# Layer 0 attention: separate queries and keys of 64 rows, two query tiles scored in the two row halves of the array

## What was changed

The key weights are loaded twice side by side, so that the key projection `kT` carries the 64 key rows in both halves of the partitions. The queries of the odd tiles are projected to partitions 0 to 63 and those of the even tiles to 64 to 127, in two column halves of the array, scaled by ScalarE into `qT`. Scores are made by pairs of tiles (1 and 0, 3 and 2): each tile contracts over 64 rows, in its own row half of the array. The folded product `wqk` goes. The second pair stands behind the value projection; the score products of tile 2 (ahead of the projections) and tile 3 (behind `up(i, 0)`) go from their old places.

```diff
-                dve.tensor_copy(wv[:, :], pY[:, 0:D])
-                dve.tensor_scalar(wqk[:, :], pY[:, D:2 * D], -float(KD) ** -0.5, None, ALU.mult).then_inc(products_kept.sem, 1)
+                dve.tensor_copy(wv[:, :], pY[:, 0:D]).then_inc(products_kept.sem, 1)
...
+        rows_of_tile = lambda t: slice(0, KD) if t % 2 else slice(KD, 2 * KD)
+        by_parity = lambda z, odd: z.rearrange("p (t two q) -> p two t q", two=2, q=P)[:, odd, :, :]
...
                     if front:
+                        act.wait_ge(*k_ready.at(i, 1))
+                        act.copy(kT[:, i % 2, :], pG[:, :]).then_inc(k_kept.sem, 1)
                         act.wait_ge(*q_ready.at(i, 1))
-                        act.copy(qT[:, i % 2, :], pG[:, :]).then_inc(q_kept.sem, 1)
+                        act.activation(qT[:, i % 2, :, :].rearrange("p t q -> p (t q)"), pY[:, 0:2 * P], ACT.Copy, scale=-float(KD) ** -0.5).then_inc(q_kept.sem, 1)
...
-                def scores(i, t):
-                    if t >= 2:
-                        pe.wait_ge(*exp_made.at(i, t - 1))
-                    elif i:
-                        pe.wait_ge(*exp_made.at(i - 1, t + 3))
-                    n = (t + 1) * P
-                    pe.matmul(pS[:, t % 2, 0:n], qT[:, i % 2, t * P:n], xnT[:, i % 2, 0:n], start=True, stop=True)
-                    pe.matmul(pS[:, t % 2, t * P:n], identb[:, :], maskb[:, :], start=False, stop=True,
-                              skip_group_check=True).then_inc(scored.sem, 1)
+                def scores(i, pair):
+                    if i or pair:
+                        pe.wait_ge(*exp_made.at(i, 2 * pair))
+                    for t in (2 * pair + 1, 2 * pair):
+                        half_of = rows_of_tile(t)
+                        pe.matmul(pS[:, t % 2, 0:(t + 1) * P], qT[half_of, i % 2, t // 2, :], kT[half_of, i % 2, 0:(t + 1) * P], start=True, stop=True,
+                                  tile_position=(half_of.start, 0))
+                    for t in (2 * pair, 2 * pair + 1):
+                        pe.matmul(pS[:, t % 2, t * P:(t + 1) * P], identb[:, :], maskb[:, :], start=False, stop=True,
+                                  skip_group_check=True).then_inc(scored.sem, 1)
+
+                def keys_and_queries(i):
+                    pe.wait_ge(*xT_kept.at(i, 1))
+                    if i:
+                        pe.wait_ge(*gate_made.at(i - 1, HC))
+                    if i >= 2:
+                        pe.wait_ge(*s_made.at(i - 2, 1))
+                    pe.matmul(pG[:, :], wkk[:, :], xnT[:, i % 2, :], start=True, stop=True).then_inc(k_ready.sem, 1)
+                    for odd in (1, 0):
+                        half_of = rows_of_tile(odd)
+                        last = pe.matmul(pY[half_of, 0:2 * P].rearrange("p (t q) -> p t q", t=2), wq[:, :], by_parity(xnT[:, i % 2, :], odd), start=True, stop=True,
+                                         tile_position=(0, half_of.start))
+                    last.then_inc(q_ready.sem, 1)
...
                         down(a, 0)
                         scores(a, 0)
-                        scores(a, 1)
...
                     if attends:
                         down(a, 1)
-                        scores(a, 2)
                     if front:
-                        pe.wait_ge(*xT_kept.at(i, 1))
-                        if i:
-                            pe.wait_ge(*gate_made.at(i - 1, HC))
-                        pe.matmul(pG[:, :], wqk[:, :], xnT[:, i % 2, :], start=True, stop=True).then_inc(q_ready.sem, 1)
+                        keys_and_queries(i)
                     if attends:
                         turn(a, 0)
                     if front:
                         for t in range(NT):
                             last = pe.matmul(pU[:, t * P:(t + 1) * P], xnT[:, i % 2, t * P:(t + 1) * P], wv[:, :], start=True, stop=True)
                         last.then_inc(v_ready.sem, 1)
+                    if front and attends:
+                        scores(a, 1)
                     if attends:
                         turn(a, 1)
                     if r == B:
                         query_products(0)
+                        scores(a, 1)
                     if front:
                         gate(i, 0)
                         up(i, 0)
-                    if attends:
-                        scores(a, 3)
                     if front:
                         gate(i, 1)
```

More of the change, by code:

```diff
@@ L215, in layers_0_and_1 @@
         ident, maskb, identb = m.sb("ident", [P, P]), m.sb("maskb", [P, P], BF16), m.sb("identb", [P, P], BF16)
-        wqT, wkT, wqk = m.sb("wqT", [KD, P]), m.sb("wkT", [KD, P]), m.sb("wqk", [P, P])
+        wq, wkk = m.sb("wq", [P, KD]), m.sb("wkk", [P, 2 * KD])
         wv1T, wv2, wv = m.sb("wv1T", [KD, P]), m.sb("wv2", [KD, P]), m.sb("wv", [P, P])
@@ L226, in layers_0_and_1 @@
         xn, projected = m.sb("xn", [P, 2, NT, D]), m.sb("projected", [P, 4, S])
-        xnT, qT = projected[:, 0:2, :], projected[:, 2:4, :]
+        xnT, kT = projected[:, 0:2, :], projected[:, 2:4, :]
         v = m.sb("v", [P, 2, NT, D])
@@ L261, in layers_0_and_1 @@
         q_all = m.sb("q_all", [P, S, H])
+        qT = q_all[:, :, :].rearrange("p t h -> p (t h)")[:, 0:4 * P].rearrange("p (i t q) -> p i t q", i=2, t=2)
         top, total1, inv1 = [m.sb(n, [P, 2, GROUP]) for n in ("top", "total1", "inv1")]
@@ L276, in layers_0_and_1 @@
         xT_ready, xT_kept = per("xT_ready", 1), per("xT_kept", 1)
+        k_ready, k_kept = per("k_ready", 1), per("k_kept", 1)
         q_ready, q_kept, v_ready, v_kept = per("q_ready", 1), per("q_kept", 1), per("v_ready", 1), per("v_kept", 1)
@@ L328, in layers_0_and_1 @@
         group = lambda z: z.rearrange("p (b j) -> p b j", b=GROUP)
-        first_weights = [(wqT[:, :], w["L0_wqT"]), (wkT[:, :], w["L0_wkT"]), (wv1T[:, :], w["L0_wv1T"]), (wv2[:, :], w["L0_attn_w_v2"]),
+        first_weights = [(wq[:, :], w["L0_attn_w_q"]), (wkk[:, :], w["L0_wkk"]), (wv1T[:, :], w["L0_wv1T"]), (wv2[:, :], w["L0_attn_w_v2"]),
                          (ident[:, :], w["ident"])]
@@ L1013, in attend @@
                         pe.wait_ge(*s_made.at(i - 1, 1))
+                    if t == 0 and i + 1 < B:
+                        pe.wait_ge(*q_kept.at(i + 1, 1))
                     for u in range(t + 1):
@@ L1024, in gate @@
                     else:
-                        pe.wait_ge(*q_kept.at(i, 1))
+                        pe.wait_ge(*k_kept.at(i, 1))
                     pe.matmul(pG[:, :], wg[:, c * P:(c + 1) * P], xnT[:, i % 2, :], start=True, stop=True).then_inc(gate_ready.sem, 1)
@@ L1121, in _ @@
                 pe.wait_ge(first_loaded, 16 * len(first_weights))
-                pe.matmul(pY[:, 0:D], wv1T[:, :], wv2[:, :], start=True, stop=True)
-                pe.matmul(pY[:, D:2 * D], wqT[:, :], wkT[:, :], start=True, stop=True).then_inc(products_ready.sem, 1)
+                pe.matmul(pY[:, 0:D], wv1T[:, :], wv2[:, :], start=True, stop=True).then_inc(products_ready.sem, 1)
                 turn_x(0)
@@ L2456, in host_arrays @@
     pad = lambda z: np.concatenate([z, np.zeros((HID4P - HID4, D), z.dtype)])
-    keep("L0_attn_w_v2")
-    out["L0_wqT"], out["L0_wkT"] = t(a["L0_attn_w_q"]), t(a["L0_attn_w_k"])
+    keep("L0_attn_w_q", "L0_attn_w_v2")
+    out["L0_wkk"] = np.ascontiguousarray(np.concatenate([a["L0_attn_w_k"]] * 2, axis=1))
     out["L0_wv1T"] = t(a["L0_attn_w_v1"])
```

## The computation

```python
xn = _layernorm(x, axis=-1)
s = _L0_attn_ref(xn, L0_attn_w_q, L0_attn_w_k, L0_attn_w_v1, L0_attn_w_v2)   # causal softmax(q k^T / sqrt(64)) v
g = _silu(_L0_ffn_ref(xn, L0_ffn_w_gate, L0_ffn_w_up, L0_ffn_w_down))
x = x + s * g
# q = xn @ w_q  (128 -> 64), k = xn @ w_k (128 -> 64), v = xn @ w_v1 @ w_v2
```

## The kernel as it stood

| what | value |
|---|---|
| median time of 3 runs | 486.63 us (482.26 to 524.04) |
| span of the profiled execution (no time of its own is given beside it) | 477.4 us |
| spans of the eight cores | 471.8 to 477.4 us |
| mean granted TensorE clock, by core | 0.964 to 0.980 |
| TensorE matmul busy | 416.6 us (87%) |
| TensorE weight load busy | 298.8 us (63%) |
| VectorE busy | 321.1 us (67%) |
| ScalarE busy | 263.7 us (55%) |
| layer 0 score products, without masks | 22.1 us busy, 64 instructions |

### Its profile

One profiled execution on the slowest core, in us unless ns is written; L12 is line 12 of the kernel. 1 busy time (PEld: TensorE's weight loads), 2 busy tenths in 40 slices (PEclk: granted clock), 3 DMA queues, 4 the chain that ended last, 5 costly groups with the idle time before them and its releaser, 6 DMA issues. The chain is left out here.

```text
span 477.4 us, 8553 instructions; the slowest of 8 cores (471.8 to 477.4 us)
## 1 busy us (share of the span) xinstructions
PE 416.6 (87%) x2933; PEld 298.8 (63%) x2958; DVE 321.1 (67%) x806; ACT 263.7 (55%) x663; POOL 75.0 (16%) x146
## 2 busy tenths in 40 slices
PE   3899999999999978998766778888969999999984
PEld 2376657766769647997544656666744567777543
DVE  1579898999884655588594879897344667672117
ACT  3356757766666375666242777888622532225770
POOL 2113343244213102131261000000000000000000
PEclk9999999999999999899899788999977999999999
DMA  5976000000000073000158999999578660000000
GB/s 118 262 177 177 23 22 3 22 24 1 23 23 22 25 198 112 0 1 1 23 158 196 274 242 275 278 280 254 136 225 288 162 89 1 1 1 6 1 0 23
DMA packets 66905, 49.54 MB, mean 104 GB/s; under 512 B 7271, under 2 KB 62619, under 8 KB 66715
## 3 DMA queue, kind: packets, MB, share of 16 engines
q1 hardware_dynamic: 65294, 46.62, 36.8%
q0 software_dynamic: 704, 1.59, 1.5%
q10 hardware_dynamic: 864, 0.79, 0.6%
HBM read 30.81 MB, written 18.09 MB: 102 GB/s over the span
## 5 line engine op out<-in xcount | busy, mean ns | idle before, releaser
L1766 ACT ACTIVATE c_prob<-c_pS,c_low 128x128 f32<-128x128 f32 (+1 forms) x64 | 34.9, 546 | 16.1 <-DVE c_low L1670 16.1
L2277 ACT ACTIVATE d_hid<-d_pX 128x512 f32<-128x512 f32 x32 | 18.9, 599 | 43.8 <-PE d_pX L2347 43.8
L1880 PE MATMUL c_pT<-c_ident,c_prob 128*128 128x128 f32 x160 | 31.3, 297 | 7.9 <-ACT c_probT L1773 4.0
L2347 PE MATMUL d_pX<-d_xnT,wup 128*128 128x512 f32 x64 | 31.7, 608 | 1.0 <-ACT d_hid L2277 1.0
L2358 PE MATMUL d_pX<-d_wdown,d_hid 128*128 128x128 f32 x224 | 29.6, 279 | 0.0
L1026 PE MATMUL a_pG<-a_projected,a_wg 128*128 128x512 f32 x48 | 26.4, 633 | 3.2 <-DVE a_act_in L532 3.1
L2358 PEld LDWEIGHTS d_pX<-d_wdown,d_hid 128*128 128x128 f32 x224 | 27.0, 192 | 1.9 <-issue 1.0
L2296 ACT ACTIVATE d_probT<-d_pX 128x512 f32<-128x512 f32 (+1 forms) x48 | 20.9, 565 | 8.4 <-PE d_pX L2391 5.0
L757 ACT ACTIVATE a_prob<-a_pS,a_low 128x128 f32<-128x128 f32 (+3 forms) x32 | 16.9, 527 | 15.4 <-DVE a_low L544 15.4
L1033 PE MATMUL a_pU<-a_projected,a_wu 128*128 128x512 f32 x48 | 25.1, 604 | 0.1
L2200 DVE TENSOR_REDUCE d_low<-d_pY 128x1 f32<-128x256 f32 (+3 forms) x42 | 19.6, 486 | 7.6 <-PE d_pY L2335 7.5
(11 more groups left out here) (452 smaller groups left out, 1118.9 us busy)
## 6 DMA issues: line engine op xcount, KB each, us to landing
band_dram<-c_prob SPq DMA_DIRECT2D x32, 192.0 KB, 4.3
c_rel<-rel_dram SPq DMA_DIRECT2D x26, 192.0 KB, 4.8
rel_dram<-c_by_place SPq DMA_DIRECT2D x16, 256.0 KB, 4.7
c_band<-band_dram SPq DMA_DIRECT2D x16, 256.0 KB, 4.8
x_all<-x SPq DMA_DIRECT2D x8, 256.0 KB, 5.7
rel_dram<-a_beside SPq DMA_DIRECT2D x8, 256.0 KB, 4.0
ln_rows<-a_ln SPq DMA_DIRECT2D x8, 256.0 KB, 2.3
wup<-L_upT SPq DMA_DIRECT2D x8, 256.0 KB, 6.6
```

The source lines that it names most:

```text
L1766: act.activation(prob[:, h % 3, at_prob(n):at_prob(n) + k_of(n)], pS[:, n % SB, 0:k_of(n)], ACT.Exp, bias=low[:, n:n + 1], scale=-1.0, acc ...
L1880: last = pe.transpose(pT[:, bank_of["item", n], u * P:(u + 1) * P], prob[:, n // NT % 3, at_prob(n) + u * P:at_prob(n) + (u + 1) * P], ide ...
L2277: act.activation(hid[:, e % 2, c, :], up_bank(n), ACT.Gelu).then_inc(hid_made.sem, 1)
L2347: pe.matmul(up_bank(n), wup[:, e, c * P:(c + 1) * P], xnT[:, :], start=True, stop=True).then_inc(up_ready.sem, 1)
```

## Timing with the edit

Run time went up by 1.6%.

The changed kernel is slower: 492.51 us against 484.44 us (medians of 4 runs each), ratio 1.0163 with a 95% interval of 1.0118 to 1.0209. In a second comparison it took 489.89 us against 482.83 us, ratio 1.0147 (1.0102 to 1.0191). The profiled execution took 489.71 us, with a span of 487.9 us on its slowest core.

The account below looks back on a forecast made before the run. TensorE was taken to pace layer 0, VectorE close behind. Saving 0.43 us a slot, 3.4 over eight, partly lost to a longer gap before gate(1), left 1 to 2 us of gain: 485.0 us, between 478.5 and 491.5.

Parts of the forecast that it names:

- That TensorE saves 0.43 us a slot: Layer 0: overlapping row halves save 0.86 us a slot, the new query product costs 0.43; net 3.4 us over eight.
- That the gap ahead of the second gate product grows by 0.2 to 0.4 us in most rounds: Layer 0, between up product and gate(1): moving the 512-column score product ahead lengthens TensorE's idle 0.67 us by 0.2 to 0.4.
- That VectorE caps the gain: Layer 0 rounds: less than a tenth can be gained before VectorE takes over; where it sets gate(1), nothing arrives.
- That TensorE need not wait long for the extra copy on ScalarE: Layer 0: ScalarE gets one more 256-column copy, about 0.47 us, for which TensorE need not wait long.
- TensorE sets the pace: Layer 0's steady rounds: TensorE is busy 11.21 and 11.50 of 11.50 us, VectorE 11.19 and 10.66.
- The rival named in the prediction: Layer 0: no overlap, query product 0.86 us, lost filler up to 0.86; 14 us, 500.4 us; slower by over 2%: 0.07.

## Review

### Why the prediction was wrong

The forecast was 485.0 us, a gain of 1 to 2 us in layer 0 on a median of 486.6, in a range of 478.5 to 491.5 us; the kernel took 492.5 us against 484.4 (489.9 against 482.8 in a second comparison). The main cause of the slowdown is in layer 0: in round 1 TensorE gets to the first gate product 1.28 us later than before, the second gate product, which hangs on it, begins 1.08 us later, and the work from the first to the last down product of the layer takes 132.5 us instead of 128.6. Of these 3.9 us, 2.6 come from the score product that was moved ahead of the first gate product, and 1.3 from the split array with its query product, which the forecast had counted as a saving of 3.4 us.

**That TensorE saves 0.43 us a slot: the step that failed. Its mechanism, that a score pair costs its wider tile, was right, and the term was mis-sized to the wrong sign.** The halves do overlap fully. A pair of 256 and 128 columns took 0.63 us, one of 512 and 384 took 1.05 us, exactly what the wider tile alone took in the split array when the two were kept apart. But each visit to the split array adds 0.15 to 0.2 us to the product: 512 columns took 0.86 us on the whole array and 1.05 us on a half. There are three visits in a slot, two for score pairs and one for the queries. The score products fell from 2.21 to 1.68 us, a saving of 0.53 and not 0.86 us; the new query product cost 0.59 and not 0.43 us; and the whole-array work beside the visits stretches as well, by 0.3 us in all (the value projection from 0.89 to 0.99 us). Together the halves delay the first gate product by about 0.35 us a round instead of bringing it forward by 0.43. The row of layer 3 that was read for the overlap held some of this price: eight passes of 512 columns in four column groups took 1.00 us, where two such passes take 0.86 us on the whole array.

The Trainium skill, TensorEngine Tiling (Array Packing), Key Properties, says that changing the tiling mode drains the TensorE. The nearly constant 0.15 to 0.2 us at every width agrees with that. The same page of the Trainium skill gives up to two times for a dimension of at most 64 (Theoretical Speedup). In this trace a pair does run in the time of its wider tile, and the short visits give much of that back.

**That the gap ahead of the second gate product grows by 0.2 to 0.4 us in most rounds: right in its mean size.** With only the score product of 512 columns moved ahead, and nothing else of the change, the stretch from the first to the last down product grew from 128.6 to 131.2 us and the total by 0.47% (0.24% to 0.71%). That is 0.37 us a round, but unevenly: 0.92, 0.40, 0.77 and 0.52 us in rounds 1, 4, 5 and 7 of the seven, nothing in the others. The moved 0.86 us delay the first gate product, and from there a chain runs: first gate product, tanh on ScalarE, gating on VectorE, second gate product, at best 2.43 us. In its old place the score product lay inside this chain and cost almost nothing: in round 1 the chain took 2.64 us with it. With the query projection of the kernel before issued twice a round, 0.9 us of work added ahead of the first gate product and none moved, the stretch grew by nearly the same, 2.5 us. Putting other TensorE work into the gap of the changed kernel brought only 1.7 us back (130.8 us), and in rounds 1, 4 and 5 nothing: there TensorE waited for VectorE's chain a little later instead.

**That VectorE caps the gain: borne out, though for more rounds than was read.** The rows behind "TensorE sets the pace" were of rounds 4 and 5. In rounds 2 and 3 TensorE waited for VectorE already before the change (0.89 and 0.67 us ahead of the second gate product), and these two rounds did not change by more than 0.03 us on core 0, while rounds 1 and 5 lost 1.27 and 1.12 us.

**That TensorE need not wait long for the extra copy on ScalarE: right.** The copy of 256 columns was put at 0.47 us and took 0.40 us; in round 1 it ended 1.9 us before the first gate product.

**What the forecast had no term for: the clock behind layer 0.** Clock lost is a core's span times one minus its mean granted clock. Compared on one chip, the changed kernel lost 2.8 us more of it in the mean of the cores (17.9 against 15.1 us), which with 4.4 us of work makes its 7.2 us. A pure delay of 1.8 or 3.6 us at the end of layer 0 lost no more clock than the kernel before on its chip (18.9 and 19.1 against 19.1 us), and the moved score product alone lost none; the query projection issued twice in every round lost 1.7 us. Why some versions lose clock behind layer 0 and others do not stays open.

The rival named in the prediction was that the halves do not overlap, and that the lost filler, the score product between the up and the second gate product, costs its full 0.86 us a slot, 14 us in all. Its first half was wrong: the halves overlap. Its second half was right in kind, at 2.6 us instead of 6.9.

### What to carry to other kernels

Price a split of the array by visits: the overlap was complete, but every visit to the split array added 0.15 to 0.2 us to its product here, and up to 0.1 us to the work ahead of it, so by these numbers a split pays only where many or wide products run in one visit. And before moving work, ask which product heads the chain through the other engines: 0.86 us moved ahead of it lengthened four of seven rounds by 0.4 to 0.9 us, with TensorE's total work unchanged.

### What the runs showed of the hardware

Two row halves overlap fully in float32, where every product is two passes: 0.63 us for 256 and 128 columns together, 0.63 us for the 256 alone.

The granted clock can fall where the record shows TensorE busy without a pause: on core 5 of the changed kernel it was 0.79 in a stretch with 8.00 of 8.00 us busy, right behind one of 7.00 of 7.00 us busy at full clock, and inside that stretch, from 153 to 154 us, 0.50, the lower of its two levels (1.2 of 2.4 GHz). Among the work just before the fall are 16 matmuls of only 8 columns (from 150.00 us, 1.90 us together); whether they are the reason was not tested. The columns are from:to, length, busy time and instructions of PE, PEld, DVE, ACT and POOL, clock, DMA share, GB/s.

```profile
145.00:152.00 7.00, 7.00 (x52) 5.63 (x51) 3.65 (x8) 3.35 (x7) 2.40 (x2) 1.00 0.00 1
152.00:160.00 8.00, 8.00 (x52) 6.87 (x51) 3.24 (x17) 3.89 (x10) 1.78 (x5) 0.79 0.00 0
153.00:154.00 1.00, 1.00 (x6) 1.00 (x6) 0.97 (x7) 0.59 (x2) 0.00 (x0) 0.50 0.00 0
```

And the same kernel, the one before, lost 15 us of clock on one chip and 19 us on another, with medians of 481.7 and 486.5 us. Each was one occasion, so it may be the occasion as well as the chip.
